# Experts' first matrices held in TensorE's array, one copy for each pair of slots, in a four-layer feed-forward kernel

## The chip, the cores and the metric

The kernel runs on one core of one Trainium2 chip. The metric is the device time of one execution in microseconds; lower is better.

## The reference

A tensor x of 64 batches × 64 tokens × 256 features goes through four layers, each with a conditioning step and a feed-forward step. Only the last layer's mixture of experts is touched by the change:

```
logits = h @ router_w + router_b            # 4096 tokens, 8 experts
top 2 experts per token, softmax weights
for each expert e and each token it got:
    out[token] += weight * (gelu(h @ rw1[e] + rb1[e]) @ rw2[e] + rb2[e])
# h: 256 features, rw1: 256 x 512, rw2: 512 x 256
```

A shared expert of the same shape is added for all tokens.

## The kernel before

Everything is written by hand: each engine has its own program, order is the order of the code, and semaphores tie the engines together. Layers 0 to 2 and the shared part of layer 3 come first. While the shared part runs, GpSimd scatters each token's row (256 features, then the weight, then the token's number: 258 values) into a table in HBM, `z_rows`, twice per token, so that rows of one expert lie together and each expert's rows are padded to a multiple of 256.

`layer3_experts` then works on that table. 256 rows of one expert are a pair of slots, 128 rows are a slot; there are 39 pairs (`NDUO`) and 78 slots (`NSLOT`). All products are made of float32 values split into a high and a low part, three matmuls for each product (helper `products`, L74). `ewHL` holds the split matrices of all eight experts in SBUF; the expert of a pair is read from a small table `tabi` into a register. For each slot:

- SyncE loads 128 rows into `zr` (`load_rows`, L1302), a ring of eight slots
- TensorE turns them (`ex_z`, L1918, two transposes); ScalarE and VectorE split the result into `zxH` and `zxL` (L1979, L2018)
- `first`: the rows stand in the array and the expert's first matrix moves past: six matmuls of 512 columns into `ex_h`; VectorE adds the bias `b1r` (L2033), ScalarE applies Gelu (L1991)
- `turn_hidden`: four transposes of the hidden values (`ex_x`, L1938), split by ScalarE and VectorE into `exH` and `exL` (L1997, L2040)
- `second`: the hidden values stand in the array, the second matrix moves past: 12 matmuls of 256 columns into `ex_o`
- ScalarE multiplies by the row's weight (`et`, L2003), VectorE adds weight × bias (`eo`, L2049)
- GpSimd adds the 128 finished rows to the output in HBM (`out`, L1907), an indirect DMA with addition. Ahead of each pair it waits until all earlier additions have landed, since a token can stand in two experts' rows

The engines' programs are skewed: while TensorE does `first` of slot t it does `turn_hidden` of t-1 and `second` of t-2. A loop body holds eight slots. Meanwhile, for the first 14 slots, ScalarE and VectorE also split the matrices of experts 1 to 7 (`high`, L1973 and `low`, L2013), half an expert per slot; the raw matrices come by DMA.

A barrier stands between the shared part and the experts. The last things ahead of it: SyncE waits until all rows are scattered, then loads the first eight slots' rows.

Of the kernel before, what the change touches and what calls it, by code (L numbers as in the profile page):

```python
# [80 lines left out]
def place(nc, m, name, shape, dt, at):  # L81
# [6 lines left out]
          ("f2_b1", 1024), ("f2_b2", 256), ("c3_b1", 1024), ("c3_b2", 192), ("sb1", 512), ("sb2", 256))  # L88
NROWS = 48
# [15 lines left out]
def common_memory(nc, m):  # L105
# [10 lines left out]
    const("biases", 48)  # L116
# [31 lines left out]
def prepare(nc, m, d, sem):  # L148
# [17 lines left out]
    with nc.psum_tensor("prep_psum", [P, 5, 512], F32) as ps:  # L166
# [42 lines left out]
        with nc.Block() as block:  # L209
            @block.tensor  # L210
            def _(pe):

                pe.wait_ge(sem.prep_load, 16 * n_loads)
                nc.tensor.transpose(ps[:, 0, 0:48], m.t_rows[:], m.ident[0:48, 0:48]).then_inc(sem.prep_pe, 1)
# [9 lines left out]
            def _(dve):  # L224
# [32 lines left out]
                mark(nc.vector.tensor_copy(m.biases[:], ps[:, 0, 0:48]))  # L257
# [1017 lines left out]
def expert_memory(nc, m):  # L1275

    place(nc, m, "ewHL", [P, NE, 2, NW], F32R, m.work)
    for e, at in enumerate((112, 120, 80, 88, 96, 104, 128, 136)):
# [3 lines left out]
    place(nc, m, "b1r", [P, NE, HS], F32, 0)  # L1282
# [13 lines left out]
def load_rows(sp, m, sem, z_rows, pair, rep, half):  # L1296

    row = sp.value_load(m.tabi[0:1, ds(pair + P, 1)], min_val=0, max_val=SPARE + (NE - 1) * DUO)
    if rep >= RING:
        sp.wait_ge(sem.added, 32 * (pair - RING // 2 + 1))  # L1300
    row = apart(sp, row + P * half)
    sp.dma_start(m.zr[:, rep % RING], z_rows[ds(row, P), :]).then_inc(sem.zr_loaded[rep % RING], 16)  # L1302


def layer3_shared(nc, m, d, sem, z_rows, out):
# [50 lines left out]
    with nc.psum_tensor("l3_h", [P, 4, CH], F32) as ps_h, nc.psum_tensor("l3_o", [P, KD, CH], F32) as ps_o, \  # L1356
# [4 lines left out]
        def _(sp):  # L1361
# [20 lines left out]
            sp.dma_start(m.b1r[:, 0:NE - 1], d.eb1[0:NE - 1].partition_broadcast(P)).then_inc(sem.eb_loaded, 16)  # L1382
# [429 lines left out]
        def _(pool):  # L1812
# [48 lines left out]
def layer3_experts(nc, m, d, sem, z_rows, out):  # L1861

    W = m.work
    TURN = 8
    place(nc, m, "zxH", [P, 2, KD, P], F32R, W + 144 * KB)
    place(nc, m, "zxL", [P, 2, KD, P], F32R, W + 146 * KB)
    place(nc, m, "ehF", [P, 2, HS], F32, W + 148 * KB)
    place(nc, m, "exH", [P, 2, KS, P], F32R, W + 152 * KB)
    place(nc, m, "exL", [P, 2, KS, P], F32R, W + 164 * KB + 256)
    place(nc, m, "et", [P, 2, D], F32, W + 168 * KB + 256)  # L1870
    place(nc, m, "eo", [P, RING, D], F32, 24 * KB)

# [284 lines left out]
```

## Time and profile before

| | |
|---|---|
| median of 3 runs | 1512.3 us (1510.94 to 1514.03) |
| the profiled execution | 1514.93 us, its span 1513.2 us |
| TensorE busy | 83% of the span |
| VectorE, ScalarE, GpSimd busy | 59%, 46%, 30% |
| first instruction of the experts' stage on TensorE | 1188.7 us |

The span is the time from the first to the last recorded instruction; the execution's own time is 1.7 us longer. Busy time does not tell what an engine is waited for; that is read from the order of time in one stage.

### The profile page before, as it was taken

How to read it: one execution, taken by the hardware profiler on the slowest of the kernel's cores; microseconds unless marked ns; L12 is line 12 of the kernel's file. 1: busy time of each engine (PE TensorE's matmuls, PEld its weight loads, DVE VectorE, ACT ScalarE, POOL GpSimd, SP SyncE). 2: the span in 40 equal slices, each digit the busy share in tenths (PEclk: the TensorE clock that was granted, in tenths of full speed). 3: DMA queues.
4: the chain of work that ended last, by engine and by line, in shares of the span. 5: the costliest groups of instructions: out<-in, count | busy, mean ns of one | idle time of the engine just before them, and what ended most of it. 6: DMA issues, size and time to landing. Idle time of an engine off the chain costs nothing. (4 is left out here: it accounts for less than half of the span.)

```text
span 1513.2 us, 23654 instructions
## 1 busy us (share of the span) xinstructions
PE 1252.0 (83%) x6163; PEld 925.3 (61%) x6172; DVE 895.3 (59%) x1656; ACT 697.1 (46%) x1331; POOL 449.8 (30%) x406
## 2 busy tenths in 40 slices
PE   4689994547776737999997999999997589999995
PEld 3433331213344425887885888888886478888885
DVE  2424456997999945344334666665665376555553
ACT  2234443747855523353343555444553354444442
POOL 2200001673256644000002133333223243434443
PEclk9999997788987767999998999999997699999998
DMA  5000001000010004313204001111139734444443
GB/s 188 0 1 0 0 0 56 0 0 0 0 56 1 0 22 159 98 55 98 69 0 77 1 29 43 42 42 42 38 115 287 258 57 71 69 70 67 70 72 44
DMA packets 79590, 87.00 MB, mean 57 GB/s; under 512 B 15436, under 2 KB 72228, under 8 KB 79268
## 3 DMA queue, kind: packets, MB, share of 16 engines
q1 hardware_dynamic: 56898, 54.17, 12.2%
q0 software_dynamic: 16608, 27.08, 9.1%
q10 hardware_dynamic: 6018, 4.97, 1.1%
q8 instruction: 29, 0.48, 0.1%
q14 instruction: 37, 0.30, 0.1%
HBM read 54.87 MB, written 31.33 MB: 57 GB/s over the span
## 5 line engine op out<-in xcount | busy, mean ns | idle before, releaser
L1907 POOL DMA_INDIRECT out<-eo,zr x78 | 123.0, 1577 | 188.3 <-DVE eo L2049 173.6
L74 PE MATMUL ex_o<-ewHL,exH 128*128 x624 | 122.7, 294 | 6.9 <-DVE exL L2040 5.6
L1991 ACT ACTIVATE ehF<-ex_h 128x512 f32<-128x512 f32 x78 | 46.6, 598 | 159.9 <-DVE ex_h L2033 159.9
L74 PE MATMUL ex_h<-ewHL,zxH 128*128 x312 | 105.9, 421 | 7.7 <-ACT ehF L1991 3.7
L2040 DVE TENSOR_TENSOR exL<-ex_x,exH 128x512 fp32r<-128x512 f32 x78 | 54.0, 692 | 88.5 <-ACT exH L1997 88.5
L1040 PE MATMUL l_o<-gH,w_out 128*128 128x512 f32 x128 | 68.1, 532 | 43.4 <-POOL gL L976 28.2
L74 PEld LDWEIGHTS ex_o<-ewHL,exH 128*128 128x128 f32 x624 | 96.9, 191 | 10.3 <-issue 10.2
L1151 ACT ACTIVATE h2H__5181<-l_h,biases 128x512 fp32r<-128x512 f32 x64 | 44.1, 689 | 113.1 <-PE l_h L74 108.9
L1830 POOL CAST w2H<-we 128x512 fp32r x64 | 41.0, 662 | 181.9 <-PE l_e L74 175.2
L416 PE MATMUL l_h<-Y,cnw 128*128 128x512 f32 x192 | 89.4, 609 | 4.1 <-PEq L303 4.1
L74 PE MATMUL ex_o<-ewHL,exL 128*128 x312 | 88.6, 284 | 0.0
L1271 POOL DMA_INDIRECT z_rows<-zt,posc x64 | 66.5, 1039 | 68.5 <-DVE zt L1745 30.0
L74 PE MATMUL l_e<-w2H,h3aH 128*128 128x320 f32 x256 | 81.4, 318 | 4.5 <-DVE w2L L1633 2.4
L74 PE MATMUL l_e<-w2H,h3aL 128*128 128x320 f32 x256 | 79.1, 309 | 0.0
L74 PE MATMUL l_e<-w2L,h3aH 128*128 128x320 f32 x256 | 79.1, 309 | 0.0
L976 POOL TENSOR_TENSOR gL<-hid,gH 128x512 fp32r<-128x512 f32 x40 | 59.1, 1486 | 64.1 <-ACT gH L960 55.2
L1040 PEld LDWEIGHTS l_o<-gH,w_out 128*128 128x128 f32 x128 | 30.7, 240 | 71.9 <-POOL gL L976 40.1
L1201 DVE TENSOR_TENSOR h2L__5182<-h2F__5180,h2H__5181 128x512 fp32r<-128x512 f32 x64 | 46.2, 722 | 48.1 <-ACT h2F__5180 L1152 48.1
L74 PEld LDWEIGHTS ex_h<-ewHL,zxH 128*128 128x128 f32 x312 | 54.5, 190 | 28.5 <-issue 19.9
L685 PE MATMUL l_lap<-X,lap 128*128 (+1 forms) x64 | 37.7, 746 | 38.0 <-DVE ab L776 20.3
L416 PEld LDWEIGHTS l_h<-Y,cnw 128*128 128x128 f32 x192 | 35.9, 193 | 53.6 <-issue 46.3
L960 ACT ACTIVATE gH<-hid 128x512 fp32r<-128x512 f32 x64 | 40.1, 627 | 59.6 <-DVE hid L1019 59.6
(326 smaller groups left out, 3583.5 us busy)
## 6 DMA issues: line engine op xcount, KB each, us to landing
cw<-in_c_w SPq DMA_DIRECT2D x64, 256.0 KB, 2.9
zr<-z_rows SPq DMA_DIRECT2D x78, 129.0 KB, 2.0
z_rows<-pad SPq DMA_DIRECT2D x32, 258.0 KB, 5.6
ew<-in_ew POOLq DMA_DIRECT2D x12, 512.0 KB, 8.9
X<-in_xT SPq DMA_DIRECT2D x8, 512.0 KB, 11.2
out<-xt ACTq DMA_DIRECT2D x8, 512.0 KB, 3.4
cw<-in_c_wT SPq DMA_DIRECT2D x8, 256.0 KB, 7.0
raw_w<-in_f_w SPq DMA_DIRECT2D x2, 1024.0 KB, 6.2
```

The lines of the kernel that those rows point to most:

```text
L74: last = nc.tensor.matmul(out, weights[a], data[b], start=start and n == 0, stop=stop and n == len(PARTS) - 1)
L416: last = nc.tensor.matmul(ps_h1[:, x, h], cnw1[:, k, ts(h, P)], m.Y[:, k, ts(c, CH)], start=k == 0, stop=k == KD - 1)
L960: nc.scalar.activation(m.gH[:, k % GS], m.hid[:, t], ACT.Identity).then_inc(sem.g_high, 1)
L976: eng.tensor_tensor(m.gL[:, k % GS], m.hid[:, t], m.gH[:, k % GS].bitcast(F32), ALU.subtract).then_inc(done, 1)
L1040: last = nc.tensor.matmul(ps_o[:, c % 2, h], m.w_out[:, k, ts(h, P)], g[:, k % GS], start=k == 0 and n == 0, stop=k == KF1 - 1 and n == 1)
L1151: nc.scalar.activation(m.h2H_[:, j], ps_h[:, j % 4], ACT.Relu, bias=bias(m, "f2_b1", j))
L1201: nc.vector.tensor_tensor(m.h2L_[:, j], m.h2F_[:, j % 4], m.h2H_[:, j].bitcast(F32), ALU.subtract)\
L1271: pool.indirect_dma_start(z_rows, bass.IndirectOffsetOnAxis(ap=m.posc[:, q, k:k + 1], axis=0), m.zt[:, q, k], None).then_inc(sem.scattered ...
L1830: pool.tensor_copy(m.w2H[:, :, part(b)], m.we[:, ds(e, 1)].rearrange("p e k o -> p (e k) o")).then_inc(sem.we_high, 1)
L1907: pool.indirect_dma_start(out, bass.IndirectOffsetOnAxis(ap=m.zr[:, t % RING, TOKEN:TOKEN + 1].bitcast(I32), axis=0), m.eo[:, t % RING], N ...
L1991: nc.scalar.activation(m.ehF[:, rep % 2], ps_h[:, rep % 2], ACT.Gelu).then_inc(sem.eh_act, 1)
L2040: nc.vector.tensor_tensor(m.exL[:, r].rearrange("p k n -> p (k n)"), ps_x[:, r], m.exH[:, r].rearrange("p k n -> p (k n)").bitcast(F32), A ...
```

## The change

One pair of slots is now the unit of work for all engines but GpSimd and SyncE's loads.

- `standing` (new, VectorE): for each pair, one copy of the expert's first matrices, high and low, from `ewHL` into `w1c` (128 × 2048 values, two buffers), and one of its bias columns into `b1c` (128 × 4)
- `first`: a 128 × 128 block of `w1c` stands in the array, and the 256 rows of the pair move past, 24 matmuls of 256 columns for a pair. The hidden values so come out already turned: `turn_hidden` is gone, and with it the tile `ex_x`, `ehF` and the bias addition of VectorE. Its register read is gone too
- ScalarE applies bias and Gelu in one instruction, eight of 128 × 256 for a pair: four into `exH` (rounded to the high part) and four back into `ex_h` in full precision, from which VectorE takes `exL`
- `second` is unchanged in its matmuls
- the row's weight and token are copied out of `zr` into a small ring `zw` of eight pairs (two copies of 128 × 2), so `zr` is free for a new load when its rows have been turned, not when the output has landed; the indirect DMA takes its indices from `zw`
- the first biases `b1r` are no longer loaded 128-fold by DMA (1.8 MB and 0.26 MB); they come as 32 more rows of a table that is turned at the very start of the kernel (48 rows become 80)
- ahead of the barrier four slots' rows are loaded in place of eight, the second biases `b2r` are not waited for, and experts 2 and 3 are loaded by GpSimd behind the barrier, in front of 4 to 7
- a loop body holds eight pairs

```diff
@@ load_rows
-    if rep >= RING:
-        sp.wait_ge(sem.added, 32 * (pair - RING // 2 + 1))
+    slot = (2 * rep + half) % RING
+    if rep >= RING // 2 and half == 0:
+        sp.wait_ge(sem.zx_low, pair - RING // 2 + 1)
@@ layer3_shared, sync
-            sp.dma_start(m.b1r[:, 0:NE - 1], d.eb1[0:NE - 1].partition_broadcast(P)).then_inc(sem.eb_loaded, 16)
...
-            for t in range(RING):
-                load_rows(sp, m, sem, z_rows, t // 2, t, t % 2)
-            sp.wait_ge(sem.eb_loaded, 32)
+            for t in range(4):
+                load_rows(sp, m, sem, z_rows, t // 2, t // 2, t % 2)
@@ layer3_shared, gpsimd
-            pool.wait_ge(sem.e_mm, NC * PAIRS)
-            for e in range(2, 4):
-                load_expert(pool, m, d, e, sem.ew_loaded[e])
@@ layer3_experts, tensor
+            def first(p, rep):
+                pe.wait_ge(sem.w1_copied, p + 1)
+                pe.wait_ge(sem.zx_low, p + 1)
                 if rep >= 2:
+                    pe.wait_ge(sem.ex_low, 2 * (p - 1))
+                for j in range(KS):
+                    for k in range(KD):
+                        last = products(nc, ps_h[:, rep % 2, j], [m.w1c[:, rep % 2, i, k, ts(j, P)] for i in range(2)],
+                                        [x[:, rep % 2, k] for x in (m.zxH, m.zxL)], k == 0, k == KD - 1)
+                    last.then_inc(sem.eh_mm, 1)
...
             def body(at):
...
+                if rep + 1 < NDUO:
+                    turn_in(p + 1, rep + 1, at.next)
+                if rep < NDUO:
+                    first(p, rep)
+                if within(rep - 1, 0, NDUO):
+                    second(p - 1, rep - 1)
@@ layer3_experts, scalar
+            def hidden(p, rep):
+
+                if rep >= 2:
+                    act.wait_ge(sem.eo_mm, 2 * (p - 1))
+                for g in range(2):
+                    act.wait_ge(sem.eh_mm, KS * p + 2 * g + 2)
+                    for j in (2 * g, 2 * g + 1):
+                        nc.scalar.activation(m.exH[:, rep % 2, j], ps_h[:, rep % 2, j], ACT.Gelu, bias=m.b1c[:, rep % 2, j:j + 1])
+                    for j in (2 * g, 2 * g + 1):
+                        last = nc.scalar.activation(ps_h[:, rep % 2, j], ps_h[:, rep % 2, j], ACT.Gelu, bias=m.b1c[:, rep % 2, j:j + 1])
+                    last.then_inc(sem.ex_act, 1)
@@ layer3_experts, vector
+            def standing(q, rep):
+
+                e = dve.value_load(m.tabi[0:1, ds(q, 1)], min_val=0, max_val=NE - 1)
+                if rep >= 2:
+                    dve.wait_ge(sem.eh_mm, KS * (q - 1))
+                    dve.wait_ge(sem.ex_act, 2 * (q - 1))
+                if rep < NE:
+                    dve.wait_ge(sem.ew_low, 2 * (rep + 1))
+                nc.vector.tensor_copy(m.b1c[:, rep % 2], b1[:, ds(e, 1)].rearrange("p o k -> p (o k)")).then_inc(sem.b1_copied, 1)
+                nc.vector.tensor_copy(m.w1c[:, rep % 2].rearrange("p i k n -> p i (k n)"),
+                                      m.ewHL[:, ds(e, 1), :, 0:N1].rearrange("p o i n -> p (o i) n")).then_inc(sem.w1_copied, 1)
...
             def body(at):
...
+                p, rep = at.p, at.rep
+                if rep + 1 < NDUO:
+                    turned(p + 1, rep + 1, at.next)
+                    if rep + 1 < NE:
+                        low(rep + 1, 0)
+                        low(rep + 1, 1)
+                    standing(p + 1, rep + 1)
+                if rep < NDUO:
+                    hidden(p, rep)
+                if within(rep - 1, 0, NDUO):
+                    result(p - 1, rep - 1)
```

The order of instructions on TensorE late in the experts' stage, before. `first` of one slot begins at the first row; `ex_x` is the transposing of the hidden values, `ex_o` is `second` (its other rows repeat).

```order
L1918 MATMUL ex_z<-ident,zr 128x128 x2
L1922 TENSOR_LOAD tabi
L1922 ISA x2
L74 ISA
L74 MATMUL ex_h<-ewHL,zxH 128x512
L74 ISA
L74 MATMUL ex_h<-ewHL,zxH 128x512
L74 MATMUL ex_h<-ewHL,zxL 128x512
...
L1938 MATMUL ex_x<-ident,ehF 128x128 x4
L1942 TENSOR_LOAD tabi
```

The same place in the changed kernel, for a pair. The rows with `w1c` repeat until there are 24 matmuls.

```order
L1927 MATMUL ex_z<-ident,zr 128x128 x4
L74 MATMUL ex_h<-zxH,w1c 128x256
L74 MATMUL ex_h<-zxL,w1c 128x256
L74 MATMUL ex_h<-zxH,w1c 128x256 x2
L74 MATMUL ex_h<-zxL,w1c 128x256
...
L1942 TENSOR_LOAD tabi
L1942 ISA x2
L74 ISA
L74 MATMUL ex_o<-ewHL,exH 128x256
```

What moved: the register read (TENSOR_LOAD, ISA) ahead of `ex_h` and the four `ex_x` are gone, and the moving operand of `ex_h` is now half as wide in twice as many matmuls per slot's worth of rows.

On VectorE, one slot before:

```order
L2018 TENSOR_TENSOR zxL<-ex_z,zxH 128x256
L2029 TENSOR_LOAD tabi
L2029 ISA x2
L2033 ISA
L2033 TENSOR_TENSOR ex_h<-ex_h,b1r 128x512
L2040 TENSOR_TENSOR exL<-ex_x,exH 128x512
L2045 TENSOR_LOAD tabi
L2045 ISA x2
L2049 ISA
```

And one pair in the changed kernel (two slots' rows):

```order
L2040 COPY zw<-zr 128x2
L2041 COPY zw<-zr 128x2
L2045 TENSOR_TENSOR zxL<-ex_z,zxH 128x512
L2024 TENSOR_LOAD tabi
...
L2030 COPY b1c<-biases 128x4
L2031 ISA
L2031 COPY w1c<-ewHL 128x2048
L2054 TENSOR_TENSOR exL_11529<-ex_h,exH 128x512 x2
...
L2065 SCALAR_TENSOR_TENSOR eo<-b2r,zw,et 128x256 x2
```

What moved: two bias additions of 128 × 512 for each pair have gone, and the 128 × 2048 copy and three small ones have come, the large one ahead of the pair's `exL` and of the earlier pair's `eo`.

## Rows read from the trace of the kernel before

**Rows 1.** The page, part 1: busy time and share of the span.

```profile
PE 1252.0 (83%) x6163; PEld 925.3 (61%) x6172; DVE 895.3 (59%) x1656; ACT 697.1 (46%) x1331; POOL 449.8 (30%) x406
```

**Rows 2.** Windows: stretch, busy time of each engine, granted clock, DMA share, GB/s.

```profile
1180.00:1200.00 20.00, 8.72 (x34) 6.16 (x34) 5.89 (x9) 5.89 (x11) 5.91 (x8) 0.66 0.88 301
1220.00:1240.00 20.00, 17.69 (x106) 14.28 (x105) 13.67 (x21) 11.72 (x23) 7.31 (x5) 1.00 0.33 54
1340.00:1380.00 40.00, 38.93 (x253) 33.81 (x253) 23.24 (x42) 18.40 (x44) 17.23 (x12) 1.00 0.43 69
```

**Rows 3.** Waits from 1200 us on: waiter, releaser, us, times, longest.

```profile
POOL out L1907 <- DVE eo L2049: 173.6, 38, 14.9
PE ex_o L74 <- DVE exL L2040: 5.6, 9, 0.8
```

**Rows 4.** Timeline of TensorE, one slot in the steady stretch: start, us, operation.

```profile
1366.69 0.73 PE L74 MATMUL ex_h<-ewHL,zxH 128*128 x2
...
1368.18 0.60 PE L1938 MATMUL ex_x<-ident,ehF 128*128 128x128 f32 x4
1368.53 0.48 PE L74 MATMUL ex_o<-ewHL,exH 128*128 x2
...
1370.06 0.38 PE L1918 MATMUL ex_z<-ident,zr 128*128 128x128 f32 x2
1370.27 0.72 PE L74 MATMUL ex_h<-ewHL,zxH 128*128 x2
```

**Rows 5.** Timeline of GpSimd: first output addition of pairs 0, 1, 6 and 37.

```profile
1209.92 2.28 POOL L1907 DMA_INDIRECT out<-eo,zr  x1 [14.93 <-DVE eo L2049]
...
1218.47 1.55 POOL L1907 DMA_INDIRECT out<-eo,zr  x1 [4.35 <-DVE eo L2049]
...
1262.54 1.55 POOL L1907 DMA_INDIRECT out<-eo,zr  x1 [3.77 <-DVE eo L2049]
...
1496.53 1.55 POOL L1907 DMA_INDIRECT out<-eo,zr  x1 [3.54 <-DVE eo L2049]
```

**Rows 6.** Groups by shape: count, busy us, mean ns of one, idle before.

```profile
L1991 ACT ACTIVATE ehF<-ex_h 128x512 f32<-128x512 f32 x78 | 46.6, 598 | 159.9 <-DVE ex_h L2033 159.9
L2003 ACT ACTIVATE et<-ex_o,zr 128x256 f32<-128x256 f32 x78 | 38.2, 490 | 3.2 <-PE ex_o L74 3.2
...
L2040 DVE TENSOR_TENSOR exL<-ex_x,exH 128x512 fp32r<-128x512 f32 x78 | 54.0, 692 | 88.5 <-ACT exH L1997 88.5
L2049 DVE SCALAR_TENSOR_TENSOR eo<-b2r,zr,et 128x256 f32<-128x256 f32 x78 | 37.8, 485 | 20.9 <-issue 10.9 <-DMA out<-eo,zr 3.8 <-ACT et L2003 1.3
L2013 DVE TENSOR_TENSOR ewHL<-ew,ewHL 128x1024 fp32r<-128x1024 f32 x14 | 17.2, 1227 | 1.2 <-ACT ewHL L1973 1.0
...
L1166 DVE COPY xs<-X 128x1024 f32 x6 | 4.1, 685 | 0.0
...
L1762 DVE CAST posc<-posf 128x8 int32<-128x8 f32 x8 | 1.4, 172 | 0.7
```

**Rows 7.** Timelines of GpSimd, SyncE and TensorE around the barrier.

```profile
1171.28 0.96 POOL L1271 DMA_INDIRECT z_rows<-zt,posc  x1 [0.30 <-issue]
```

```profile
1179.41 8.41 SPq L1302 DMA_DIRECT2D zr<-z_rows  x8
```

```profile
1188.67 1.08 PE L1918 MATMUL ex_z<-ident,zr 128*128 128x128 f32 x4 [18.38 <-PEq L1358]
```

**Rows 8.** Timelines of VectorE and GpSimd where a two-input SBUF operation met an issue.

```profile
1218.54 1.22 DVE L2013 TENSOR_TENSOR ewHL<-ew,ewHL 128x1024 fp32r<-128x1024 f32 x1
...
1237.06 1.22 DVE L2013 TENSOR_TENSOR ewHL<-ew,ewHL 128x1024 fp32r<-128x1024 f32 x1
1237.08 2.62 POOL L1907 DMA_INDIRECT out<-eo,zr  x1 [6.07 <-DVE eo L2049]
```

**Rows 9.** The chain that ended last, its end: start, us, what.

```profile
1498.38 3.77 DMA out<-eo,zr
...
1502.90 1.55 POOL out L1907
```

More of the change, by code:

```diff
@@ L115, in common_memory @@
     const("ident", P)
-    const("biases", 48)
+    const("biases", NROWS)
     m.small = c
@@ L1891, in rows @@
             def rows(at):
[L1892 to L1894 removed]
+                if at.rep < NDUO:
+                    for half in range(2):
+                        load_rows(sp, m, sem, z_rows, at.p, at.rep, half)
+            for q in range(2, TURN):
+                for half in range(2):
+                    load_rows(sp, m, sem, z_rows, q, q, half)
             steps(sp, rows, [1, GROUPS - 1, GROUPS])
@@ L1898, in _ @@
         def _(pool):
-            for e in range(4, NE):
+            for e in range(2, NE):
                 load_expert(pool, m, d, e, sem.ew_loaded[e])
@@ L1953, in body, with turn_in @@
-            def body(at):
-                t, rep = at.t, at.rep
-                if rep + 1 < NSLOT:
-                    turn_in(t + 1, rep + 1, at.turn + (rep % RING + 1) // RING)
-                if rep < NSLOT:
-                    first(t, rep, at.pair)
-                if within(rep - 1, 0, NSLOT):
-                    turn_hidden(t - 1, rep - 1)
-                if within(rep - 2, 0, NSLOT):
-                    second(t - 2, rep - 2, at.pair - 1)
-            turn_in(0, 0, 0)
+            def turn_in(q, rep, loads):
+                for half in range(2):
+                    slot = (2 * rep + half) % RING
+                    pe.wait_ge(sem.zr_loaded[slot], 16 * loads)
+                    if half == 0 and rep >= 2:
+                        pe.wait_ge(sem.zx_low, q - 1)
+                    for k in range(KD):
+                        last = nc.tensor.transpose(ps_z[:, rep % 2, k, ts(half, P)], m.zr[:, slot, ts(k, P)], m.ident[:])
+                last.then_inc(sem.zx_mm, 1)
@@ new lines, in second @@
+            def second(p, rep):
+                e = pe.value_load(m.tabi[0:1, ds(p, 1)], min_val=0, max_val=NE - 1)
+                for half in range(2):
+                    if rep >= 1:
+                        pe.wait_ge(sem.et_act, 2 * (p - 1) + half + 1)
+                    for k in range(KS):
+                        if half == 0:
+                            pe.wait_ge(sem.ex_low, 2 * p + k // 2 + 1)
+                        w = [m.ewHL[:, ds(e, 1), i, N1 + k * D:N1 + (k + 1) * D].rearrange("p o n -> p (o n)") for i in range(2)]
+                        last = products(nc, ps_o[:, half, 0:D], [x[:, k, ts(half, P)] for x in (m.exH[:, rep % 2], exL[rep % 2])],
+                                        w, k == 0, k == KS - 1)
+                    last.then_inc(sem.eo_mm, 1)
@@ new lines, in turned @@
+            def turned(q, rep, loads):
+                first = 2 * rep % RING
+                for half in range(2):
+                    dve.wait_ge(sem.zr_loaded[first + half], 16 * loads)
+                if rep >= KEPT:
+                    dve.wait_ge(sem.added, 32 * (q - KEPT + 1))
+                nc.vector.tensor_copy(m.zw[:, rep % KEPT, :, 0:1], m.zr[:, first:first + 2, WEIGHT:WEIGHT + 1]).then_inc(sem.zw_kept, 1)
+                nc.vector.tensor_copy(m.zw[:, rep % KEPT, :, 1:2].bitcast(I32), m.zr[:, first:first + 2, TOKEN:TOKEN + 1].bitcast(I32))\
+                  .then_inc(sem.zw_kept, 1)
+                dve.wait_ge(sem.zw_kept, 2 * (q + 1))
+                dve.wait_ge(sem.zx_high, q + 1)
+                nc.vector.tensor_tensor(m.zxL[:, rep % 2], ps_z[:, rep % 2], m.zxH[:, rep % 2].bitcast(F32), ALU.subtract)\
+                  .then_inc(sem.zx_low, 1)
```

203 lines of the change are left out of this document (77 added, 126 removed), and 4 rows, old and new, of the table INPUTS.

## The prediction, made before the changed kernel ran

> **What bounds the kernel now.** I read the page's first part, then the windows of the last 330 us, where all of the change but a few rows at the kernel's start lies, then one slot of TensorE's timeline there, then GpSimd's timeline as a clock for the pairs. Over the whole span TensorE is busy 83% [rows 1]; from 1340 to 1380 us it is busy 38.93 of 40 us at full granted clock, while VectorE has 23.24, ScalarE 18.40 and GpSimd 17.23 [rows 2]. So from there on TensorE's own work is the bound: it waits for `exL`, its commonest wait, only 5.6 us in 300 [rows 3]. GpSimd waits 173.6 us for finished rows [rows 3], so the output is behind TensorE and not in front of it. The pairs tick off in GpSimd's first additions [rows 5]: pairs 6 to 37 take (1496.53 - 1262.54) / 31 = 7.55 us each, pairs 1 to 6 (1262.54 - 1218.47) / 5 = 8.81 us each, because there the matrices are still being split (TensorE 17.69 of 20 us). At the stage's start TensorE is busy 8.72 of 20 us at clock 0.66 [rows 2]: a dead stretch behind a barrier.
>
> What a slot costs TensorE [rows 4]: `first` from 1366.69 to 1368.18, 1.49 us for six matmuls of 512 columns; hidden transposes 0.35; `second` from 1368.53 to 1370.06, 1.53 us for 12 of 256 columns; two row transposes 0.21. That is 3.58, for a pair 7.16; the 0.39 up to 7.55 are register reads ahead of `first` and the loop's turn.
>
> **The change, part by part.**
>
> *TensorE in the steady stretch.* A matmul of 256 columns with its own load costs 1.53 / 12 = 0.128 us in `second` [rows 4]. The new `first` has just that shape, 24 for a pair: 3.06. `second` stays at 3.06, four row transposes 0.42, the hidden transposes (0.70) are gone. Sum 6.54. One register read is left in a pair where there were four, and a loop's turn comes once in eight pairs: I take 0.11 of the 0.39. So 6.65 us a pair, against 7.55. Bounds: 6.4 (no gap, and 0.12 for a matmul) and 6.95 (all of the 0.39). Note that `first` itself gains nothing (3.06 for 2.98): the gain is the transposes and the gaps.
>
> *ScalarE.* For a pair: one `zxH` of 512 columns at about 0.60 (the 512-wide Gelu's mean), eight Gelu of 256 with a per-row operand at 0.49 (nearest: `et`, 256 wide with such an operand, 490 ns), two `et` at 0.49 [rows 6]: 5.5 us. If the 256-wide Gelu cost as much as the 512-wide one (0.60), 6.4. Both are under 6.65.
>
> *VectorE.* The price of the copy into `w1c` (128 × 2048, SBUF to SBUF) is bounded by the 1024-wide copy at 0.685 twice, 1.37, and by the pace of a two-input operation, 1.227 for 1024 less 0.692 for 512 [rows 6], that is 0.535 for 512 and so 1.227 + 2 × 0.535 = 2.30. I take 1.37, since it is the same operation. A pair then has: two copies of weight and token and one of bias at 0.17, `zxL` 0.69, the copy 1.37, two `exL` 1.38, two `eo` 0.97 [rows 6]: 4.9 us, at the upper bound 5.9; under 6.65 either way. Where is it late? Within a pair TensorE's order is turn, `first`, `second` of the pair before. `w1c` for the next pair is ready some 4 us into the pair and needed at 7; `exL` of a pair is ready at about 6 and needed at 10. Each has some 3 us of slack, so its cover is TensorE's own work.
>
> *GpSimd.* It issues two additions, then waits for them to land. Its shortest cycle is the last one of the trace, 1502.90 - 1496.53 = 6.37 us [rows 5, 9], of which the last landing is 3.77. That is under 6.65 by 0.28 only. So far it had 1.2 us to spare.
>
> What could lengthen it is VectorE's copy. At 1237.08 an addition was issued 0.02 us behind the start of a 1.22 us operation of VectorE with both inputs in SBUF, and it took 2.62 in place of 1.55; at 1218.54 such an operation began 0.07 us behind the issue, and the issue took its 1.55 [rows 5, 8]. So an issue is held up if it starts inside such an operation, not if it started before. In the schedule above the copy starts about 0.5 us behind the second addition's start. By the rows it then costs nothing, and I put nothing into the sum. The Trainium skill, "SBUF — State Buffer", section "SBUF: two separate sides", says that VectorE's float32 copy from SBUF to SBUF locks GpSimd out of the shared port pair for its whole length, and that GpSimd then can't write its DMA descriptors. The trace agrees as far as the 2.62 us go; for an issue already begun it shows no hold-up, but with another operation than a copy. By the page every copy that meets an issue would cost the chain its whole length. That is the first rival below.
>
> *The first seven pairs.* VectorE also makes two `low` of 1.227 a pair: 4.9 + 2.5 = 7.4, with its register reads about 7.9 us, and it is then the bound (ScalarE: 5.5 + 2 × about 1.0 = 7.6). From pair 0 to pair 6 at the output: before 1262.54 - 1209.92 = 52.6; after 5 × 7.9 + 7.0 = 46.5. Saved 6.1. With the copy at 2.30, 5 us of this are gone.
>
> *Filling.* From the first row transpose to the first addition it takes 1209.92 - 1188.67 = 21.2 us now [rows 5, 7]. Worked out for the new order: rows split by 2.5; 24 matmuls, nine of them at half clock, to 6.3; `w1c` of pair 1 is behind two `low` and so ready at 7.5; `first` of pair 1 to 10.4; first half of `second` to 12.2; `et`, `eo` to 13.6. Saved 7.6. This is the least certain term (4 to 9).
>
> *The start of the stage.* SyncE's loads of eight slots' rows take 8.41 us and stand between the last landing and the barrier [rows 7]; four are left: 4.2 us earlier. They start at 1179.41, 7.2 us behind the end of the last scatter's issue (1171.28 + 0.96), while a quiet landing takes 3.77 - 1.55 = 2.2 behind the end of the issue [rows 9]; DMA is busy with 301 GB/s around it [rows 2]. With the broadcast biases and experts 2 and 3 out of the queues (3.8 MB) I take 3.3 us of the 5. Together 7.5, bounds 4.2 and 9.2. The experts' loads behind the barrier then land while the first pairs run; expert 2 is needed some 8 us into the stage. If it is late, it costs once, 1 to 3 us.
>
> *At nothing:* the 80-row table at the kernel's start, the weight and token copies (0.34 us a pair, in VectorE's slack; without it they'd cost 13 us), the earlier reload of `zr` (nobody waits for it).
>
> *The sum:* -7.5 - 7.6 - 6.1 - 31 × (7.55 - 6.65) + 0.3 (the last pair's cycle, 6.65 for 6.37) = -48.8. The profiled execution took 1514.9 us with a span of 1513.2; it would take 1466, its span 1464.4. The median shown is 2.6 us below the profiled time, so I predict 1463.5, say **1464 us**.
>
> **The rivals.**
>
> *GpSimd's additions become the bound.* The copy holds up one issue for each pair by its whole length: 6.37 + 1.22 to 1.37 = 7.6 to 7.75 us a pair. Then the steady stretch gains nothing and only the other terms stay: 1464 + 31 × 1.0 = 1495. For it: the 2.62 us row, and a spare of only 0.28 us, so that any lateness locks the two engines together. Against it: VectorE's copy starts behind the issue, and only every pair's second addition is near it. A milder form, a landing 0.5 us longer, gives 6.9 a pair and 1472.
>
> *ScalarE becomes the bound*, if the eight Gelu cost 0.60 and each pair also waits for TensorE's halves: about 7.0 a pair, 1475. For it: 6.4 us of work in 6.65. Against it: nothing about the 256-wide row of 0.49.
>
> *TensorE packs tighter:* 6.4 a pair and the full 9.2 at the start: 1464 - 7.8 - 1.7 = 1454.
>
> *Slower than before:* the copy runs at the two-input pace (2.30) and each one holds up an addition in full: 6.37 + 2.30 = 8.67 a pair, 1464 + 31 × 2.02 = 1527. It decides from a cycle of 6.65 + 48.3 / 31 = 8.2 us on, that is a hold-up of 1.85 us for each pair. For it: only the same row as above. Against it: 0.685 for 1024.
>
> **How the numbers follow.** TensorE bound, 1456 to 1474: 0.58. Tighter than that: 0.08. GpSimd's or ScalarE's cycle, 1474 to 1498: 0.26. Slower than before: 0.06; about equal, where a hold-up of 1.8 us or a code-fetch stall eats just the gain: 0.02. The range from 1451 to 1492 leaves out the slow cases and the end of the first rival. This kernel's measurement tells 0.2% (3 us) from no change. Faster 0.92, same 0.02, slower 0.06.
>
> **What would show it.** In the changed kernel's profile: `ex_h` matmuls starting 0.12 to 0.13 us apart, and GpSimd's first additions 6.65 us apart from pair 6 on; TensorE busy over 95% there. TensorE's first row transpose at about 1181. GpSimd's waits still on `eo` and not on DMA; if they are on DMA, and issues of over 1.55 us are common, the first rival holds. The copy at 1.2 to 1.4 us. ScalarE under 6 us a pair. I am wrong if TensorE waits for `w1c`, `exL` or `zxL` in the steady stretch, or if the first addition comes later than 16 us after the first transpose.

## The result, and the profile after

The changed kernel takes 1445.8 us (median of 4 runs, 1444.53 to 1450.27) against 1512.6 for the kernel before on the same chip: a ratio of 0.956, 95% interval 0.954 to 0.959, 67 us off. Forecast were 1464, in a range of 1451 to 1492. The direction was right, the size too small by 18 us, and the time lies below the range.

The profiled execution has a span of 1442.8 us, 70.4 under that of before. It is the quickest run of the changed kernel, and the one of before was the slowest of its kind, so some 4 us of the 70.4 are choice of executions.

The page, part 1, of the changed kernel; it answers to [rows 1]:

```profile
PE 1199.1 (83%) x6327; PEld 911.5 (63%) x6328; DVE 894.9 (62%) x1695; ACT 735.3 (51%) x1448; POOL 461.9 (32%) x406
```

TensorE's share is the same 83% in a shorter span: 53 us of its busy time have gone. The shares alone would not tell that anything had changed. Windows of the changed kernel (stretch, busy time of each engine, clock, DMA share, GB/s), which answer to [rows 2]:

```profile
1180.00:1200.00 20.00, 19.39 (x145) 18.92 (x144) 17.39 (x30) 17.41 (x37) 9.75 (x9) 0.89 1.03 355
1220.00:1240.00 20.00, 19.37 (x163) 19.13 (x162) 17.35 (x34) 13.90 (x34) 11.27 (x7) 1.00 0.53 86
1320.00:1360.00 40.00, 40.00 (x338) 40.00 (x338) 29.13 (x58) 29.14 (x73) 21.34 (x13) 1.00 0.53 86
```

The last row is what a bound engine looks like: 40.00 of 40, where before it was 38.93. That small difference turned out to be the whole question. The waits of the changed kernel from 1180 us on (waiter, releaser, us, times, longest), beside [rows 3]:

```profile
POOL out L1914 <- DMA out<-eo,zw: 96.3, 38, 5.0
ACT et L1997 <- PE ex_o L74: 33.4, 38, 1.0
...
POOL out L1914 <- DVE eo L2065: 8.3, 2, 8.0
...
PE ex_h L74 <- DVE w1c L2031: 2.8, 6, 0.6
```

GpSimd no longer waits for rows (173.6 us before, 8.3 now) but for its own additions to land, while TensorE waits for the copy 2.8 us in all. ScalarE waits for TensorE: the order of before is turned round.

TensorE's timeline for one pair of the changed kernel (start, us, operation), beside [rows 4]:

```profile
1306.05 0.60 PE L1927 MATMUL ex_z<-ident,zr 128*128 128x128 f32 x4
1306.41 0.36 PE L74 MATMUL ex_h<-zxH,w1c 128*128 128x256 f32 x1
...
1309.36 0.40 PE L74 MATMUL ex_o<-ewHL,exH 128*128 x2
...
1312.24 0.49 PE L1927 MATMUL ex_z<-ident,zr 128*128 128x128 f32 x3
```

From 1306.05 to 1312.24 is a pair: 6.19 us. Four row transposes 0.36, 24 matmuls of `first` 2.95, 24 of `second` 2.88 (0.12 each), and no gap.

GpSimd's timeline, the first additions of pairs 0, 6, 37 and 38 and one between, beside [rows 5]:

```profile
1193.59 1.69 POOL L1914 DMA_INDIRECT out<-eo,zw  x1 [7.96 <-DVE eo L2065]
...
1236.09 1.55 POOL L1914 DMA_INDIRECT out<-eo,zw  x1 [2.37 <-DMA out<-eo,zw]
...
1303.35 1.95 POOL L1914 DMA_INDIRECT out<-eo,zw  x1 [2.45 <-DMA out<-eo,zw]
...
1426.61 1.55 POOL L1914 DMA_INDIRECT out<-eo,zw  x1 [2.41 <-DMA out<-eo,zw]
...
1432.33 1.55 POOL L1914 DMA_INDIRECT out<-eo,zw  x1 [2.32 <-DMA out<-eo,zw]
```

Pairs 6 to 37 take (1426.61 - 1236.09) / 31 = 6.15 us each. VectorE's and ScalarE's new operations in that stretch (beside [rows 6]):

```profile
1302.65 1.23 DVE L2031 CAST w1c<-ewHL 128x2048 fp32r x1
```

```profile
1301.93 0.84 ACT L1987 ACTIVATE exH<-ex_h,b1c 128x256 fp32r<-128x256 f32 x2 [0.77 <-PE ex_h L74]
```

The copy costs 1.23 us, and two 256-wide Gelus 0.84, so 0.42 each in a row (forecast: 1.37 and 0.49). And the start of the stage (GpSimd's last scatter, SyncE's loads of rows, TensorE's first row transpose), beside [rows 7]:

```profile
1165.98 0.96 POOL L1271 DMA_INDIRECT z_rows<-zt,posc  x1 [0.31 <-issue]
```

```profile
1170.31 9.20 SPq L1302 DMA_DIRECT2D zr<-z_rows  x8
```

```profile
1175.22 1.94 PE L1927 MATMUL ex_z<-ident,zr 128*128 128x128 f32 x8 [10.22 <-PEq L1358]
```

The sum, term by term:

| term | before | after | measured | forecast |
|---|---|---|---|---|
| start of the stage | 1188.67 | 1175.22 | -13.4 | -7.5 |
| filling: first transpose to first addition | 21.2 | 18.4 | -2.9 | -7.6 |
| pairs 0 to 6 | 52.6 | 42.5 | -10.1 | -6.1 |
| pairs 6 to 37 | 31 x 7.55 | 31 x 6.15 | -43.5 | -27.9 |
| last pair | 6.37 | 5.72 | -0.7 | +0.3 |

Of the start's 13.4, the last scatter's issue already lies 5.3 us earlier (1171.28 to 1165.98), in code that is the same in both; over the changed kernel and the seven below with the changed head it lies between 1165.69 and 1170.68, over the kernel before and its seven variants between 1167.38 and 1172.67. The two groups overlap, with medians 2.3 us apart, so most of the 5.3 is a difference between executions, and some 2 us may belong to the change. From that issue to the first transpose it takes 9.2 us for 17.4, so the change's own part is 8.2. What has to be explained is the steady stretch: 15.6 us more than forecast. GpSimd's clock of 6.15 is a little short there, since GpSimd catches up on the way; TensorE's own transposes of rows stand 6.19 us apart from 1240 to 1400.

### The profile page after: what moved, and what is told of

Same layout as the page of the kernel before. It is cut to its first block and busy times, and to the rows that moved or that the text cites. A ratio compares the mean times of both kernels' runs of the same rounds, so it can differ in the third digit from the quotient of the medians.

```text
span 1442.8 us, 22524 instructions
## 1 busy us (share of the span) xinstructions
PE 1199.1 (83%) x6327; PEld 911.5 (63%) x6328; DVE 894.9 (62%) x1695; ACT 735.3 (51%) x1448; POOL 461.9 (32%) x406
## 5 line engine op out<-in xcount | busy, mean ns | idle before, releaser
L1914 POOL DMA_INDIRECT out<-eo,zw x78 | 134.0, 1718 | 116.1 <-DMA out<-eo,zw 96.3
L74 PE MATMUL ex_h<-zxH,w1c 128*128 128x256 f32 x624 | 123.7, 291 | 4.3 <-DVE w1c L2031 2.8
L74 PE MATMUL ex_o<-ewHL,exH 128*128 x624 | 114.0, 283 | 0.0
L74 PEld LDWEIGHTS ex_h<-zxH,w1c 128*128 128x128 f32 x624 | 101.4, 194 | 6.1 <-DVE w1c L2031 4.2
L1040 PE MATMUL l_o<-gH,w_out 128*128 128x512 f32 x128 | 68.4, 534 | 42.5 <-POOL gL L976 26.5
L74 PE MATMUL ex_h<-zxL,w1c 128*128 128x256 f32 x312 | 89.1, 286 | 0.0
L1987 ACT ACTIVATE exH<-ex_h,b1c 128x256 fp32r<-128x256 f32 x156 | 66.5, 487 | 30.7 <-PE ex_h L74 30.7
L685 PE MATMUL l_lap<-X,lap 128*128 (+1 forms) x64 | 41.0, 803 | 37.5 <-DVE ab L776 19.8
```

Source lines behind the costliest of these rows:

```text
L74: last = nc.tensor.matmul(out, weights[a], data[b], start=start and n == 0, stop=stop and n == len(PARTS) - 1)
L685: last = nc.tensor.matmul(ps_lap[:, h], m.lap[:, k, ts(h, P)], m.X[:, k, ds(c * CH, CH)], start=k == 0, stop=k == KD - 1)
L1040: last = nc.tensor.matmul(ps_o[:, c % 2, h], m.w_out[:, k, ts(h, P)], g[:, k % GS], start=k == 0 and n == 0, stop=k == KF1 - 1 and n == 1)
L1914: pool.indirect_dma_start(out, bass.IndirectOffsetOnAxis(ap=m.zw[:, t // 2 % KEPT, t % 2, 1:2].bitcast(I32), axis=0), m.eo[:, t % RING], N ...
L1987: nc.scalar.activation(m.exH[:, rep % 2, j], ps_h[:, rep % 2, j], ACT.Gelu, bias=m.b1c[:, rep % 2, j:j + 1])
```

## The experiments

Each edit is given against the changed kernel or the kernel before. Ratios are to the kernel before, with 95% intervals; by them the changed kernel is at 0.956.

### Who is the bound now: TensorE or GpSimd

After the run two readings were open. GpSimd's waits are on DMA, as the first rival has it; TensorE is never idle. Half the additions to the output (one for a pair, of its second slot; the other slot's rows are left out):

```diff
@@ changed kernel, gpsimd
-            for t in range(NSLOT):
-                if t % 2 == 0 and t >= 2:
-                    pool.wait_ge(sem.added, 16 * t)
-                pool.wait_ge(sem.eo_out, t + 1)
+            for t in range(0, NSLOT, 2):
+                if t >= 2:
+                    pool.wait_ge(sem.added, 8 * t)
+                pool.wait_ge(sem.eo_out, t + 2)
...
```

> The changed kernel, but only the first slot of each pair is added to the output (39 indirect DMAs in place of 78; the second slots' rows are left out of it). GpSimd's cycle of two issues and a landing falls to some 4.2 us a pair. Theory 'both': TensorE's own work (6.19 us a pair) and GpSimd's cycle (6.15) limit the changed kernel together; then the steady pairs stay at 6.19 on TensorE and only the last additions come earlier, 4 to 7 us off the time. Rival 'GpSimd alone': TensorE runs at 6.19 only because the ring of results holds it back; then pairs fall to 5.9 or less and 12 us or more come off. Rival 'TensorE alone': less than 3 us off.

Measured: 1440.5 us (1439.62 to 1441.44), 0.952 [0.951, 0.954]. Pairs stay at 6.19 and TensorE at 40.00 of 40; only the end, where the output drains behind TensorE, is shorter, by some 5 us as the theory had it. GpSimd alone as the bound is out.

A third of `second`'s matmuls left out (low part of the matrix times high part of the values), with all additions:

```diff
@@ changed kernel, second
-                        last = products(nc, ps_o[:, half, 0:D], [...], w, k == 0, k == KS - 1)
+                        x = [x[:, k, ts(half, P)] for x in (m.exH[:, rep % 2], exL[rep % 2])]
+                        nc.tensor.matmul(ps_o[:, half, 0:D], x[0], w[0], start=k == 0, stop=False)
+                        last = nc.tensor.matmul(ps_o[:, half, 0:D], x[1], w[0], start=False, stop=k == KS - 1)
```

> The changed kernel, but the second product leaves out one of its three parts (high times low), 16 matmuls for a pair in place of 24, so TensorE has 5.23 us of work a pair in place of 6.19. Theory 'both': GpSimd's cycle (5.85 with no hold-up, 6.15 with those of the trace) takes over at once; pairs fall to 5.9 to 6.15 at the output, 0 to 9 us off the time. Rival 'TensorE alone': pairs of 5.25, 29 us or more off.

Measured: 1466.9 us (1465.74 to 1467.61), 0.970 [0.968, 0.972]. With a sixth of TensorE's work in this stage gone the kernel is 21 us **slower** than the changed one. Nobody expected this. Its windows and its waits from 1240 to 1400 us:

```profile
1320.00:1360.00 40.00, 31.52 (x255) 30.12 (x253) 25.49 (x52) 26.45 (x66) 19.22 (x12) 1.00 0.45 72
```

```profile
POOL out L1914 <- DMA out<-eo,zw: 74.8, 24, 3.6
...
DVE eo L2066 <- DMA out<-eo,zw: 30.9, 16, 2.4
PE ex_h L74 <- DVE w1c L2032: 20.6, 14, 2.1
```

TensorE is now ahead, the ring of finished rows is full, VectorE stands at `eo` until an addition has landed, and the copy behind it on VectorE makes TensorE late. GpSimd has become the bound, and it does not run at the 6.15 of the changed kernel: pairs 6 to 37 take 6.63 each, 6.98 between 1300 and 1400 us, and 6.1 from 1405 us on, when no rows are loaded any more. On SyncE the row loads are issued together with the additions (1302.81 beside additions at 1300.65 and 1302.74):

```profile
1302.81 8.53 SPq L1302 DMA_DIRECT2D zr<-z_rows  x4
```

In the changed kernel SyncE issues its two loads at 1302.12 and 1303.23, and the pair's second addition goes out only at 1305.61.

Both edits together:

> Both of the last two together: half the additions and two parts in the second product. Theory 'both': now neither holds, pairs fall to 5.2 to 5.4 us on TensorE, 25 to 38 us off. Rival 'GpSimd alone' and 'TensorE alone' expect no more than the larger of the two single effects; a third limit (VectorE or ScalarE, 4.6 us of work each) would show as pairs of 5.6 or more.

Measured: 1410.2 us (1409.46 to 1411.51), 0.932 [0.931, 0.934], pairs at 5.23, TensorE again 40.00 of 40. So TensorE is the bound of the changed kernel, and GpSimd stands close behind it. Then the same two-part kernel with row loads past the first eight slots cut to the two last values of a row (its values are then old ones):

```diff
@@ two-part kernel, load_rows
+    if rep >= RING // 2:
+        sp.dma_start(m.zr[:, slot, D:ZW], z_rows[ds(row, P), D:ZW]).then_inc(sem.zr_loaded[slot], 16)
+    else:
...
```

> The kernel with two parts in the second product (1467 us, 21 slower than the changed one), and from pair 4 on SyncE loads only weight and token of each row (8 bytes in place of 1032; TensorE turns old features). In that kernel the ring of results is full, VectorE starts at a landing, and two row loads are issued just then; landings take 4.3 us (median) in place of 3.8. Theory 'loads in step with additions': without the bytes the landings fall back to 3.8, GpSimd's cycle from 7.0 to 6.2 and the time to 1435 to 1447. Rival 'the bytes are not it' (the number of descriptors, or the hold-ups by the copy): stays above 1455.

Measured: 1449.8 us (1447.99 to 1452.03), 0.958 [0.957, 0.960], between the two expectations. From 1300 to 1400 us the pairs take 6.41 in place of 6.98, and from 1300 to 1380 additions land in 3.9 us (median) where it was 4.3. By the ratios 17 of the 21 us have gone. In the profiled executions the stretch from pair 6 to 37 gives 7 of them: it is 15 us longer than the changed kernel's with full row loads and 8 with small ones. So the bytes of the row loads are a large part of the cause. That it is their being in step with the additions is read from the times above and not shown by a run of its own, and the rest stays open.

### What the copy costs

Copy ahead of the row split on VectorE, from pair 8 on:

```diff
@@ changed kernel, vector, body
+                    if rep + 1 >= NE:
+                        standing(p + 1, rep + 1)
                     turned(p + 1, rep + 1, at.next)
                     if rep + 1 < NE:
                         low(rep + 1, 0)
                         low(rep + 1, 1)
-                    standing(p + 1, rep + 1)
+                        standing(p + 1, rep + 1)
```

> The changed kernel with one reorder on VectorE from pair 8 on: the 128 x 2048 copy into w1c is made ahead of the split of the rows (zxL) in place of behind it, so it runs about 1.5 us earlier in the pair and, at the start, away from GpSimd's first issue. Theory 'both, copy holds up GpSimd': the first issue of a pair falls from 1.8 to 1.55 us, GpSimd catches up with TensorE, and 2 to 5 us come off the changed kernel's time; the pairs on TensorE stay at 6.19. Rival 'hold-ups are free': no change within 1.5 us. Rival 'zxL late': if the split of the rows is the tighter one, TensorE waits and the time grows.

Measured: 1447.4 us (5 rounds, 1445.64 to 1448.53), 0.957 [0.956, 0.959]: no gain, where the theory had 2 to 5 us and its rival none. And from pair 8 on a copy of only 128 x 8 (the standing matrices are then old ones):

> The changed kernel with the copy into w1c left out from pair 8 on (only 8 of 2048 values are copied; the first matrices of the first experts stay there, so the first product uses the wrong expert). Theory 'both, copy holds up GpSimd': no hold-ups, GpSimd's cycle 5.8 to 5.9 us once it is behind, output catches up with TensorE: 3 to 6 us off the changed kernel's time, the same as with half the additions. VectorE's 1.23 us a pair are themselves in slack and give nothing. Rival 'VectorE's copy is on the path': over 10 us off.

Measured: 1447.7 us (1445.32 to 1448.44), 0.957 [0.955, 0.959]: the same. GpSimd's issues in that kernel:

```profile
1300.46 1.55 POOL L1914 DMA_INDIRECT out<-eo,zw  x1 [2.83 <-DMA out<-eo,zw]
...
1306.39 1.55 POOL L1914 DMA_INDIRECT out<-eo,zw  x1 [2.52 <-DVE eo L2069]
```

All 26 from 1300 to 1380 us are back at 1.55, and still nothing is gained. The expected 3 to 6 us did not come: neither the copy nor the issues that it holds up cost anything that these runs can tell, since both lie beside TensorE's work.

### The start of the stage

The old head put back: eight slots' rows ahead of the barrier, the wait for `b2r`, experts 2 and 3 ahead of it, and as many bytes of broadcast biases as before.

```diff
@@ changed kernel, layer3_shared, sync
+            for i in range(2):
+                sp.dma_start(m.b1x[:, i], d.eb2[0:NE - 1].partition_broadcast(P)).then_inc(sem.b1x_loaded, 16)
...
-            for t in range(4):
+            for t in range(RING):
                 load_rows(sp, m, sem, z_rows, t // 2, t // 2, t % 2)
+            sp.wait_ge(sem.b1x_loaded, 32)
+            sp.wait_ge(sem.eb_loaded, 16)
```

> The changed kernel with the stage's old start: 1.8 MB of broadcast loads ahead of the barrier and waited for there (of other rows, into memory that is free then, same size as the old bias load; nothing reads them), experts 2 and 3 loaded by GpSimd ahead of the barrier, eight slots' rows loaded ahead of it in place of four. Theory 'start': this costs 4.3 us for the four row loads and 3 to 4 us for slower landings of the last scatters, 6 to 9 us in all. Rival 'it happened upstream': the stage began 13.4 us earlier, 5.3 us of it in stages with the same code; if those 5.3 us too hang on the loads, 10 to 14 us. Rival 'hidden anyway': under 3 us, since the loads only move behind the barrier and delay the first pairs.

Measured: 1455.8 us (1452.19 to 1457.09), 0.962 [0.960, 0.963], pairs unchanged. Its first row transpose:

```profile
1187.07 1.94 PE L1935 MATMUL ex_z<-ident,zr 128*128 128x128 f32 x8 [17.76 <-PEq L1359]
```

The last scatter is issued at 1170.29, so 16.8 us lie between, against 9.2: the head is worth 7.6 by that distance, and 8 by the ratios (10 by the plain medians). Forecast were 7.5. The last scatter lies at 1170.29 in e2 too, which has the new head. Two slots' rows ahead of the barrier in place of four:

> The changed kernel with two slots' rows loaded ahead of the barrier in place of four. Theory 'start': the barrier comes 2.4 us earlier, but the rows of pair 1 land some 4 us behind it and TensorE turns them ahead of the first product of pair 0, which has to wait about 2 us: 0 to 1.5 us off the changed kernel's time. Rival: 2.4 us off.

Measured: 1450.2 us (1447.44 to 1451.47), 0.957 [0.955, 0.959]: nothing. There TensorE stands for rows behind the barrier instead, 1.64 and 1.45 us.

### Who was the bound before

This tells where the saving of the steady stretch came from. The first try was on TensorE's own work. In the kernel before, three of four transposes of hidden values are left out from slot 2 on:

```diff
@@ kernel before, turn_hidden
-                for k in range(KS):
+                for k in range(KS - 1 if rep >= 2 else 0, KS):
```

> The kernel before, with one of the four hidden transposes of each slot in place of four (from the third slot on; three quarters of the hidden values are old ones). Theory 'TensorE's work is the bound before': three transposes at 0.09 us, 76 slots: 20 us off the time before, pairs of 7.0 us. Rival 'the chain from engine to engine is the bound before' (Gelu waits for the bias addition, exL for exH): under 8 us off.

Measured: 1512.6 us (10 runs, 1509.83 to 1515.05), 1.000 [0.999, 1.001]. No change, where TensorE's work as the bound would have given 20 us:

```profile
1340.00:1380.00 40.00, 37.20 (x219) 30.31 (x219) 23.16 (x42) 18.42 (x44) 17.23 (x12) 1.00 0.44 69
```

TensorE lost 1.7 us of busy time in this stretch and the kernel took as long as ever. So an engine that was busy 38.93 of 40 us was not the bound. The Trainium skill, page "Perfetto Trace Analysis", section "Identifying Performance Opportunities", has the engine with the highest occupancy as the one to work on first, and warns that matmul busy time is not a good measure of how close TensorE is to roofline. On the first the measurement here decides otherwise: TensorE was busiest, at 97%, and 1.7 us less of it was worth 0.0. How far it was from roofline no run here measures.

What then sets 7.55 us? VectorE's and ScalarE's timelines of the kernel before, one slot:

```profile
1361.75 0.70 DVE L2033 TENSOR_TENSOR ex_h<-ex_h,b1r 128x512 f32<-128x512 f32 x1
1363.60 0.69 DVE L2040 TENSOR_TENSOR exL<-ex_x,exH 128x512 fp32r<-128x512 f32 x1 [1.14 <-ACT exH L1997]
1364.72 0.48 DVE L2049 SCALAR_TENSOR_TENSOR eo<-b2r,zr,et 128x256 f32<-128x256 f32 x1 [0.43 <-issue]
1365.12 0.42 DVE L2018 TENSOR_TENSOR zxL<-ex_z,zxH 128x256 fp32r<-128x256 f32 x1
1365.60 0.70 DVE L2033 TENSOR_TENSOR ex_h<-ex_h,b1r 128x512 f32<-128x512 f32 x1
```

```profile
1362.49 0.60 ACT L1991 ACTIVATE ehF<-ex_h 128x512 f32<-128x512 f32 x1 [1.91 <-DVE ex_h L2033]
1362.98 0.58 ACT L1997 CAST exH<-ex_x 128x512 fp32r<-128x512 f32 x1
```

VectorE adds the bias (1361.75), ScalarE applies Gelu to it (1362.49), and behind Gelu in ScalarE's order stands the split `exH` of the slot before (1362.98), although its input is long there. VectorE needs `exH` for `exL` (1363.60), then reads a register (0.43), does `eo` and `zxL`, and comes to the next bias addition at 1365.60. That is a circle of two engines of 3.6 to 3.9 us with no TensorE in it. Two rows of the waits of that kernel say the same ([rows 6] have them too, with 159.9 and 88.5); neither was drawn on in the forecast:

```profile
ACT ehF L1991 <- DVE ex_h L2033: 154.9, 76, 2.5
DVE exL L2040 <- ACT exH L1997: 87.3, 76, 1.2
```

So does the chain that ended last, of which the forecast used only the end [rows 9]. Followed back, it runs from 1240 to 1427 us through VectorE and ScalarE, now and then through the landing of an addition, and through not one matmul:

```profile
1361.75 0.71 DVE ex_h L2033
1362.98 0.59 ACT exH L1997
1363.60 0.59 DVE exL L2040
...
1365.60 0.71 DVE ex_h L2033
```

From 1427 to 1494 us it runs for the most part through TensorE's products in place of the circle, at the same 7.5 us a pair. So TensorE with its waits at the reads is close behind, and the chain alone does not settle which of the two is the bound; e8 above and e13 below do.

Theory from here: this circle is the bound before. Rival: register reads or matmuls of TensorE are. The circle is opened by exchanging two instructions on ScalarE, with no work left out:

```diff
@@ kernel before, scalar, body
-                if rep < NSLOT:
-                    ... activation(m.ehF, ..., ACT.Gelu)
                 if within(rep - 1, 0, NSLOT):
                     ... copy(m.exH, ...)
+                if rep < NSLOT:
+                    ... activation(m.ehF, ..., ACT.Gelu)
```

> The kernel before with one reorder on ScalarE: the rounding of the hidden values of slot t-1 (exH) stands ahead of Gelu of slot t in place of behind it. Nothing else changes. Leaving out three of four hidden transposes gave nothing, so the kernel before isn't bound by TensorE's work. Theory 'loop of VectorE and ScalarE': bias addition, Gelu, exH, exL, eo, zxL and the next addition follow one another in a circle of 3.6 to 3.85 us for each slot. With exH first the circle is open; TensorE's work (3.5 to 3.6 us a slot) takes over, pairs fall from 7.55 to 7.0 to 7.2 and 10 to 17 us come off. Rival 'TensorE with its register reads is the bound': no change, or slower because Gelu comes 0.6 us later.

Measured: 1496.0 us (5 rounds, 1493.85 to 1498.78), 0.987 [0.985, 0.989]: 19 us for an exchange of two lines. Pairs take 7.17. Its waits:

```profile
ACT ehF L1997 <- DVE ex_h L2033: 18.9, 14, 1.4
DVE exL L2040 <- ACT exH L1992: 16.1, 63, 0.3
```

The two large ones have fallen from 154.9 to 18.9 and from 87.3 to 16.1. The forecast of 10 to 17 us was passed by a little. With the transposes left out as well:

> The same reorder, and one hidden transpose in place of four from the third slot on (the others' values are old ones). Theory 'loop': with the circle open TensorE's work counts, so the transposes are now worth their 0.27 us a slot: pairs of 6.5 to 6.7, some 15 us less than the reorder alone and 25 to 33 less than before. Rival: as little as they gave alone, 0 us beyond the reorder.

Measured: 1495.2 us (1493.88 to 1496.56), 0.987 [0.985, 0.989]: still nothing for the transposes, where some 15 us were expected. TensorE's weight loads ahead of `ex_h` stand idle with no releaser in the profile ("issue", where its register read stands) for 28.7 us from 1200 us on, in e9 for 9.5: about what the transposes gave went into waiting at the reads. The circle's other side, VectorE's reads (one for each pair and kind in place of one for each slot), circle closed:

```diff
@@ kernel before, vector, for both reads
-                    e = dve.value_load(m.tabi[0:1, ds(at.pair, 1)], min_val=0, max_val=NE - 1)
+                    if rep % 2 == 0:
+                        held[0] = dve.value_load(m.tabi[0:1, ds(at.pair, 1)], min_val=0, max_val=NE - 1)
+                    e = held[0]
```

> The kernel before; VectorE reads the expert's number into a register once for each pair in place of once for each slot, for the bias addition and for the result. Theory 'loop': the read stands in the circle where it shows as 0.43 us ahead of eo; reading half as often takes 0 to 0.4 us off each pair, 3 to 15 us in all. Rival 'TensorE is the bound': no change.

Measured: 1503.6 us (1501.43 to 1504.21), 0.992 [0.991, 0.994]: 11.5 us, since a read is a link of the circle. The same edit for TensorE's two reads, circle closed:

> The kernel before; TensorE reads the expert's number once for each pair in place of once for each slot, in front of the first and of the second product. Theory 'circle': the circle of VectorE and ScalarE stays closed, so under 3 us come off. Rival 'TensorE's reads are the bound before': 6 to 15 us off.

Measured: 1513.7 us (10 runs, 1511.34 to 1514.97), 1.000 [0.999, 1.001]: nothing. Circle opened and TensorE's reads halved:

> The reorder of e9 (exH ahead of Gelu, 1496 us, pairs of 7.17) with TensorE's reads once for each pair. Theory 'work and reads': in e9 TensorE has 7.0 us of work a pair and idles 0.1 to 0.3 at reads: 0 to 4 us off e9. Rival 'reads hold it': more than 6 us off.

Measured: 1487.2 us (1485.24 to 1488.10), 0.982 [0.980, 0.984]: 7 to 9 us below e9. The theory had 0 to 4; its rival, the reads, was right. The chain of waits in its steady stretch (start, us, what), and its window:

```profile
1340.06 1.38 PE ex_h L74 x6
1341.44 0.44 PE ex_x L1942 x4
1341.87 1.43 PE ex_o L74 x12
1343.30 0.22 PE ex_z L1918 x2
```

```profile
1340.00:1380.00 40.00, 40.00 (x276) 36.31 (x275) 25.39 (x47) 20.83 (x46) 17.00 (x12) 1.00 0.49 75
```

Now TensorE is full, and its slot costs 1.40 + 0.44 + 1.43 + 0.22 = 3.49 (the next slot's `ex_h` takes 1.40), 6.95 for a pair by GpSimd's clock. That is TensorE's whole work for a pair, 92% of the 7.55 it took before; the 97% of the busy row says more than that. Only here should the transposes count, and with them left out they do:

> e14 with one hidden transpose of four from the third slot on (the others' values are old ones). Theory 'work and reads': with the idle stretches at the reads halved the transposes count at last: pairs of 6.6 to 6.9, 8 to 18 us off e14. Rival 'another circle': nothing again; then some wait other than the read sets 7.17.

Measured: 1471.9 us (1468.43 to 1472.39), 0.973 [0.971, 0.974]: 15 us below e14, pairs at 6.44 (6.6 to 6.9 were expected).

The steady stretch as a ladder, us for a pair:

| kernel | pair | ratio |
|---|---|---|
| before | 7.55 | 1 |
| before, three of four transposes out (e8) | as before | 1.000 |
| before, TensorE's reads halved (e13) | as before | 1.000 |
| before, `exH` first (e9) | 7.17 | 0.987 |
| and TensorE's reads halved (e14) | 6.95 | 0.982 |
| and three of four transposes out (e15) | 6.44 | 0.973 |
| changed kernel | 6.15 | 0.956 |

## Why the prediction was wrong

**What bounds the kernel now: wrong.** The step that failed is "So from there on TensorE's own work is the bound", with its sequel that the 0.39 up to 7.55 are register reads and the loop's turn. It rested on 38.93 of 40 us busy [rows 2] and on TensorE waiting for `exL` only 5.6 us [rows 3]. That wait was not its commonest either: its weight loads stood idle under "issue" longer, 18.5 us ahead of `ex_h` alone:

```profile
PEld ex_h L74 <- issue: 18.5, 52, 0.9
```

The bound was the circle of VectorE and ScalarE: opening it gave 19 us (e9), while taking work or reads from TensorE alone gave nothing (e8, e13). The gap was therefore not a cost that mostly stays with TensorE. With its own slot at 3.49 and not 3.58, it was 0.60 and not 0.39: 0.38 of circle (7.55 to 7.17), and behind it, hidden, 0.22 of exposed reads (7.17 to 6.95), which counted only once the circle was open.

**TensorE in the steady stretch: mis-sized,** 6.15 where 6.65 was forecast, and that is 15.6 of the 18 us. The wrong bound explains the smaller part of it: the 0.11 of gap carried over from it is 0 in the changed kernel, 3.4 us in 31 pairs (1.2 more is GpSimd's clock of 6.15 beside TensorE's 6.19). The larger part, 10.9 us, is the price of a matmul: 0.128 was `second`'s 1.53 us divided by 12, start to start, and that stretch begins with the tail of the four transposes ahead of it (0.44 by the chain in e14, 0.35 by the starts). In the middle of the same stretch nine matmuls take 1.08 us, 0.12 each:

```profile
1368.85 0.28 PE L74 MATMUL ex_o<-ewHL,exL 128*128 x1
...
1369.93 0.28 PE L74 MATMUL ex_o<-ewHL,exL 128*128 x1
```

The changed kernel has 48 for each pair at 0.12 and no hidden transposes between: 0.11 less in `first`, 0.18 in `second`, 0.06 in the row transposes. The prediction had this case, "no gap, and 0.12 for a matmul", as its lower bound and added it up wrongly: 48 × 0.12 + 0.42 is 6.18 and not 6.4. With 6.18 its rival "TensorE packs tighter" would have stood at 1464 - 14.6 - 1.7 = 1448, below the range and 2 us from the measured time. The steady saving, forecast at 0.28 for gaps and 0.62 for the products and transposes, was 0.60 for circle and reads (7.55 to 6.95) and 0.76 for the rest (6.95 to 6.19).

**VectorE, ScalarE, the copy: right.** The copy cost 1.23 (forecast 1.37) and sits in slack, as e6 shows: without it nothing changes. Gelu of 256 came in at 0.42, so the rival with ScalarE as the bound had no footing; ScalarE is busy 29.14 of 40 us, 4.5 for a pair.

**GpSimd: right in what it forecast, wrong in a number.** It is not the bound (e1, e3), and the copy's hold-ups cost nothing (e5, e6). But 6.37 was not its shortest cycle: it ran at 6.15, and the last at 5.72. The sign named for the first rival, waits on DMA and issues over 1.55 us, did appear in full (96.3 us, mean issue 1.72) while the rival was false. Being late behind one's own landings is no proof of being the bound; the test is whether anyone waits for it, and TensorE's 40.00 of 40 said no.

**The start: right in size,** 8.2 by the distance from the last scatter, 7.6 by e4, forecast 7.5. Of the further 5.3 us in the trace most is no effect of the change.

**Filling and first pairs: wrong singly, right together by luck.** The first addition came 18.4 us behind the first transpose, past the 16 named as a sign of error; pairs 0 to 6 gained 10.1 for 6.1. Together they save 13.0, forecast 13.7. No experiment took them apart. The trace shows what the filling left out: the first half of pair 0's `second` is through at about 1188.8, 13.6 us in, but ScalarE's order has the next pair's Gelus ahead of `et` (1190.82), and VectorE's has two `low`, a copy and the next pair's `exL` ahead of `eo` (1192.27).

**The slower rival** needed a hold-up of 1.85 us for each pair; an issue was held up 0.4 us, and hidden.

## What to carry to other kernels

A matrix engine can be recorded as 97% busy while something else sets the pace; before its work is taken as the bound, look whether the chain that ended last runs through it in that stretch, and follow each wait of the *other* engines round: if they close a circle without it, its length is the period. The quickest test is to leave out some of its work: here 1.7 us in 40 changed nothing, and exchanging two lines on ScalarE gave 19 us. And a price per matmul is read from the middle of a row of equal ones, not from a stretch divided by its count, which takes in the tail of whatever ran ahead.

## What the runs showed of the hardware

- An issue of an indirect DMA on GpSimd that begins inside VectorE's copy of 128 x 2048 (SBUF to SBUF, float32) is lengthened, but not by the copy's length: at 1303.35, 0.70 us into a copy of 1.23, it took 1.95 in place of 1.55. The Trainium skill, "SBUF — State Buffer", section "SBUF: two separate sides", has GpSimd shut out of the shared ports until such an operation ends; the trace agrees that there is a hold-up and that it is bounded by the copy's end (0.53 us were left, 0.40 were added). The other issues that begin inside a copy from 1245 us on go the same way: what is added is what was left of the copy, less 0.13 (0.71 of 0.84 at 1334.15, 0.06 of 0.19 at 1291.15, nothing of 0.04 at 1365.55). Without the copy all 26 issues from 1300 to 1380 us took 1.55.
- The landing of an addition depends on what else moves: from 1300 to 1380 us its median is 4.3 in the two-part kernel, where loads of 129 KB are issued in the same microseconds, and 3.9 with tiny loads; in the changed kernel, with the same 129 KB, it is 3.8. Since GpSimd waits for landings, less work on TensorE made the kernel 21 us slower. Why loads and additions fall into step in one kernel and not in the other was not settled.
- What a register read costs hung on who was the bound: halving VectorE's, which stood in the circle, gave 11.5 us, halving TensorE's 0 with the circle closed and 7 to 9 us with it open.
